# Causal masks as border rows and 64x64 triangles in half-row matmuls, a hinted loop, and layer norms on GpSimd, in a six-stage macaron block

### What does this kernel compute?

```python
x = x + 0.5 * ffn(layernorm(x))              # silu gate, hidden 384
x = x + mla(layernorm(x))                    # causal, 16 heads of 8 channels
x = x + 0.5 * ffn(layernorm(x))
x = x + 0.5 * kmoe_pair(layernorm(x))        # Kronecker experts, top 2 of 64
x = x + window_attention(layernorm(x))
x = x + 0.5 * kmoe_pair(layernorm(x))

# mla:
attn = einsum('bqhd,bkhd->bhqk', q, k) * scale
attn = where(tril(ones((T, T))), attn, -inf)
out = einsum('bhqk,bkhd->bqhd', softmax(attn), v)   # then @ Wo + bo
```

### What was edited?

- Score and mask matmuls. In place of an identity matmul over all 128 rows for each 128x128 diagonal block, a border row (a spare slot of q and k in DRAM, -1e24 where the key lies in the upper half of its block and so on) is part of the scores product, and what is left of the mask is 64x64 triangles, added by matmuls over 64 rows each, one for each half of the array and each side, and for all diagonal blocks of a bank at once.
- The products with the values wait for the exponentials they read, not for the last of the step; a transpose and a GpSimd copy change places.
- The loop of eight steps is made with a hint on its jump back.
- The spare slots are stored batch by batch.
- The six norm stages are gone. GpSimd computes `mean` and `rstd` for groups of 8 or 16 tokens while the stage before (or, for the first, the same stage) is still running; `x` is loaded in eight pieces.
- The router weights are loaded in the second ffn, and `out` is stored piece by piece in the last block.

```diff
-                for j, kb, c, n in EXP_UNITS[u]:
+                outs = [out[:, SEQ * e:SEQ * e + SEQ] for e in range(2)]
+                for nth, (j, kb, c, n) in enumerate(EXP_UNITS[u]):
                     for e in range(2):
                         half = slice(HALF * e, HALF * e + HALF)
-                        nc.tensor.matmul(out[:, SEQ * e + c:SEQ * e + c + n], KS[par][half, 2 * g + j, kb * P:(kb + 1) * P],
-                                         qx[half, j, kb * P:SEQ], start=True, stop=False)
-                    for e in range(2):
-                        mm = nc.tensor.matmul(out[:, SEQ * e + c:SEQ * e + c + P], identb[:, :], mask_k[:, :],
-                                              start=False, stop=True)
-                mm.then_inc(exp_mm, 1)
+                        nc.tensor.matmul(outs[e][:, c:c + n], KS[par][half, 2 * g + j, kb * P:(kb + 1) * P],
+                                         qx[half, j, kb * P:SEQ], start=(nth == 0), stop=False)
+                triangles(outs, [c for _, _, c, _ in EXP_UNITS[u]], tri_k, exp_mm)
+            def triangles(outs, blocks, tri, sem):
+                n, step = len(blocks), (blocks[-1] - blocks[0]) // P or 1
+                for side in range(2):
+                    for e in range(2):
+                        half = slice(HALF * e, HALF * e + HALF)
+                        into = outs[e].rearrange("p (n k) -> p n k", k=P)[:, blocks[0] // P:blocks[-1] // P + 1:step,
+                                                                          HALF * side:HALF * side + HALF]
+                        mm = nc.tensor.matmul(into, select[half, side, :], tri[half, :].unsqueeze(1).broadcast_to([HALF, n, HALF]),
+                                              start=False, stop=(side == 1))
...
                 if kb == 0:
-                    pe.wait_ge(exp_free, exps.done(i, k, "E4", 1))
+                if kb != 3:
+                    pe.wait_ge(exp_free, at(lambda s: exps.done(s - 1, ("E2", "E3", "E4")[kb])))
...
-            with eng.Fori(1, BATCH // 2 - 1) as i:
+    with nc.Fori(1, BATCH // 2 - 1, engines=[eng.engine], hint_back_edge=True) as i:
...
-            for n, dram in enumerate((q_dram, k_dram)):
-                act.dma_start(dram[:, SPARE:SLOTS, :].rearrange("r s (b t) -> r (s b) t", t=SEQ),
-                              spare[n][:, :].unsqueeze(1).broadcast_to([P, (SLOTS - SPARE) * BATCH, SEQ]))\
-                  .then_inc(spare_stored, 16)
+                    sp.dma_start(dram[:, SPARE:SLOTS, bass.ds(b * SEQ, SEQ)], spare[n][:, :, :]).then_inc(parts_stored[k], 16)
+            nc.vector.tensor_scalar(spare[0][:, 1, :], column_no[:, :], border[:, 0:1], FAR, ALU.is_lt, ALU.mult)\
+              .then_inc(spare_made, 1)
+            nc.vector.tensor_scalar(spare[1][:, 1, :], column_no[:, :], border[:, 0:1], None, ALU.is_ge)\
+              .then_inc(spare_made, 1)
...
-            link(nc.vector.tensor_tensor(mean[:, :], even, odd, ALU.add))
...
-            nc.gpsimd.tensor_tensor(rstd[:, :], var[:, :], keep["half_neg"][:, :], ALU.pow).then_inc(rstd_ready, 1)
+def norm_scales(nc, keep, pool, r, n, counted, link, c, done, each=1):
...
+    nc.gpsimd.tensor_tensor(mean, ins[:, :, 1], ins[:, :, 4], ALU.add).then_inc(link, 1)
+    nc.gpsimd.tensor_tensor(diff, ins[:, :, 1], ins[:, :, 4], ALU.subtract).then_inc(link, 1)
+    nc.gpsimd.tensor_tensor(var, ins[:, :, 2], ins[:, :, 5], ALU.add).then_inc(link, 1)
+    linked(3)
...
+    nc.gpsimd.tensor_tensor(rstd, var, const("half_neg"), ALU.pow).then_inc(done[0], 1)
...
-            sp.dma_start(out.rearrange("b (g r) d -> (b g) r d", r=RUN), keep["x"][:, :, :]).then_inc(stored, 16)
+                for c in range(NS):
+                    sp.wait_ge(S["x_done"], c + 1)
+                    sp.dma_start(rows[:, c * TOKS:(c + 1) * TOKS, :], x[:, c * TOKS:(c + 1) * TOKS, :]).then_inc(S["stored"], 16)
```

More of the change, by code:

```diff
@@ L32 @@
 LAT = 32
+PIECE = 8
 class Stage:
@@ L94, in _ @@
         def _(sp):
-            sp.dma_start(keep["x"][:, :, :], a["L0_attn_x"].rearrange("b (g r) d -> (b g) r d", r=RUN))\
-              .then_inc(loaded_x, 16)
-            sp.wait_ge(loaded_x, 16)
+            rows = a["L0_attn_x"].rearrange("b (g r) d -> (b g) r d", r=RUN)
+            for n, sem in enumerate(keep["x_loaded"]):
+                sp.dma_start(keep["x"][:, n * PIECE:(n + 1) * PIECE, :], rows[:, n * PIECE:(n + 1) * PIECE, :])\
+                  .then_inc(sem, 16)
         @block.scalar
@@ L114, in _ @@
             nc.gpsimd.memset(keep["ident"][:, :], 0.0).then_inc(zeroed, 1)
-            nc.gpsimd.memset(keep["half_neg"][:, :], -0.5).then_inc(zeroed, 1)
-            pool.wait_ge(zeroed, 2)
+            for n, value in (("half_neg", -0.5), ("half", 0.5), ("quarter", 0.25), ("per_d", 1.0 / D), ("eps", EPS)):
+                nc.gpsimd.memset(keep[n][:, :], value).then_inc(zeroed, 1)
+            pool.wait_ge(zeroed, 6)
             nc.gpsimd.affine_select(out=keep["ident"][:, :], in_=keep["ident"][:, :],
@@ new lines, with cols, const, linked @@
+NORM_LINKS = 9
+def norm_scales(nc, keep, pool, r, n, counted, link, c, done, each=1):
+    def cols(tile):
+        return tile[:, bass.ds(r, n)]
+    def const(name):
+        return keep[name][:, 0:1].broadcast_to([P, n])
+    def linked(v):
+        pool.wait_ge(link, NORM_LINKS * c + v)
+        pass_waits(pool, done[1])
+    ins = keep["stats"][:, bass.ds(r, n), :]
+    mean, rstd = cols(keep["mean"]), cols(keep["rstd"])
+    diff, var = keep["diff"][:, 0:n], keep["var"][:, 0:n]
+    pool.wait_ge(counted, each * c + each)
+    pass_waits(pool, done[1])
+    if not isinstance(c, int) or c > 0:
+        pool.wait_ge(done[0], c)
+        pass_waits(pool, done[1])
+    nc.gpsimd.tensor_tensor(mean, ins[:, :, 1], ins[:, :, 4], ALU.add).then_inc(link, 1)
+    nc.gpsimd.tensor_tensor(diff, ins[:, :, 1], ins[:, :, 4], ALU.subtract).then_inc(link, 1)
+    nc.gpsimd.tensor_tensor(var, ins[:, :, 2], ins[:, :, 5], ALU.add).then_inc(link, 1)
+    linked(3)
+    nc.gpsimd.tensor_tensor(mean, mean, const("half"), ALU.mult).then_inc(link, 1)
+    nc.gpsimd.tensor_tensor(diff, diff, diff, ALU.mult).then_inc(link, 1)
+    nc.gpsimd.tensor_tensor(var, var, const("per_d"), ALU.mult).then_inc(link, 1)
+    linked(6)
+    nc.gpsimd.tensor_tensor(diff, diff, const("quarter"), ALU.mult).then_inc(link, 1)
+    nc.gpsimd.tensor_tensor(var, var, const("eps"), ALU.add).then_inc(link, 1)
+    linked(8)
+    nc.gpsimd.tensor_tensor(var, var, diff, ALU.add).then_inc(link, 1)
+    linked(9)
+    nc.gpsimd.tensor_tensor(rstd, var, const("half_neg"), ALU.pow).then_inc(done[0], 1)
@@ L219, in split_tables, with load_routers, ffn @@
     return load, split
-def ffn(nc, keep, name, a=None, tab=None):
+def load_routers(sp, keep, a, tab):
+    loaded = keep["routers_loaded"]
+    sp.dma_start(tab["router_up"][:, :, :], a["L1_ffn_W_up"].rearrange("e (t d) -> e t d", t=TOKS)).then_inc(loaded, 16)
+    for h in range(2):
+        sp.dma_start(tab["router_down"][:, :, h, :], a["L1_ffn_W_down"].rearrange("e (h o p) -> e h o p", h=2, p=UO)[:, h])\
+          .then_inc(loaded, 16)
+        sp.dma_start(tab["bias_rows"][:, h, :], a["L1_ffn_bias_up"].rearrange("(o p) -> o p", p=UO)).then_inc(loaded, 16)
+    sp.dma_start(tab["bias_down"][:, :], a["L1_ffn_bias_down"].partition_broadcast(P)).then_inc(loaded, 16)
+    sp.dma_start(tab["scale_up"][:, :], a["L1_ffn_scale_up"].partition_broadcast(P)).then_inc(loaded, 16)
+    sp.dma_start(tab["scale_down"][:, :], a["L1_ffn_scale_down"].partition_broadcast(P)).then_inc(loaded, 16)
+def ffn(nc, keep, name, a=None, tab=None, first=False):
     x, ident = keep["x"], keep["ident"]
@@ L242, in _, with norm @@
                 load(sp)
-            @block.gpsimd
-            def _(pool):
+                load_routers(sp, keep, a, tab)
+        @block.gpsimd
+        def _(pool):
+            if tab:
                 split(pool)
+            for n in range(AT + GROUPS):
+                norm_scales(nc, keep, pool, n % GROUPS * 2 * CH, 2 * CH, counted, norm_link, n, (scaled, pool_passed), 2)
+            pool.wait_ge(scaled, AT + GROUPS)
         @block.vector
         def _(dve):
-            def norm(c, k, ring=True):
+            def norm(c, k, ring=True, group=0):
                 if ring:
                     dve.wait_ge(turned, c - 1)
+                if first:
+                    dve.wait_ge(scaled, group + 1)
+                    pass_waits(dve, dve_passed)
                 for t in range(CH):
@@ L273, in stats, with first_stats @@
                 for t in range(CH):
-                    token_stats(nc, keep, c * CH + t)
+                    ins = token_stats(nc, keep, c * CH + t)
+                ins.then_inc(counted, 1)
+            def first_stats(c0, c1):
+                if first:
+                    for c in range(c0, c1):
+                        if c * CH % PIECE == 0:
+                            dve.wait_ge(keep["x_loaded"][c * CH // PIECE], 16)
```

(185 more changed lines are left out.)

367 lines of the change are left out of this document (162 added, 205 removed).

### What did one profiled run look like?

One profiled execution on the slowest core, in us unless ns is written; L12 is line 12 of the kernel. 1 busy time (PEld: TensorE's weight loads), 2 busy tenths in 40 slices (PEclk: granted clock), 3 DMA queues, 4 the chain that ended last, 5 costly groups with the idle time before them and its releaser, 6 DMA issues. The chain is left out here.

```text
span 3187.9 us, 84199 instructions
## 1 busy us (share of the span) xinstructions
PE 2459.4 (77%) x35174; PEld 1499.1 (47%) x35174; DVE 2174.8 (68%) x3564; ACT 1009.8 (32%) x1155; POOL 539.8 (17%) x645
## 2 busy tenths in 40 slices
PE   3957499999999996946888888854554578878885
PEld 2642134444444454534555555544554355555553
DVE  3545566556555637636887888758887678878884
ACT  1223145555555541212222222212210132312230
POOL 1015411111111127310000000034443100000000
PEclk9979789999999998967998999877777789989997
DMA  1007701111111102010000000000000000000001
GB/s 60 0 31 266 239 31 54 48 51 54 48 47 51 44 2 53 0 24 1 3 3 3 3 3 3 3 6 1 1 0 0 1 2 3 3 3 3 3 3 55
DMA packets 82048, 96.21 MB, mean 30 GB/s; under 512 B 9425, under 2 KB 76658, under 8 KB 80946
## 3 DMA queue, kind: packets, MB, share of 16 engines
q1 hardware_dynamic: 72402, 82.10, 8.1%
q10 hardware_dynamic: 9312, 9.04, 0.9%
HBM read 49.19 MB, written 41.94 MB: 29 GB/s over the span
## 5 line engine op out<-in xcount | busy, mean ns | idle before, releaser
L821 DVE TENSOR_REDUCE mlaa_mx<-mlaa_maxp 128x1 f32<-128x512 f32 (+2 forms) x640 | 412.6, 687 | 314.0 <-PE mlaa_maxp L961 314.0
L766 ACT ACTIVATE mlaa_probs<-mlaa_expp 128x1024 f32<-128x1024 f32 x320 | 327.3, 1024 | 252.2 <-PE mlaa_expp L942 249.3
L1499 DVE STREAM_TRANSPOSE moe_xsT<-moe_xn 32x1024 f32<-32x1024 f32 x128 | 245.6, 1919 | 3.5
L1318 PE MATMUL moe_z<-moe_Bu,moe_xsT 64*64 64x64 f32 x4096 | 176.7, 247 | 85.0 <-DVE moe_xsT L1499 75.4
L1722 ACT COPY moe_hR<-moe_hT 64x2048 f32<-64x2048 f32 x64 | 240.3, 3755 | 0.9
L1318 PEld LDWEIGHTS moe_z<-moe_Bu,moe_xsT 64*64 64x64 f32 x4096 | 158.1, 159 | 151.7 <-issue 151.7
L1670 POOL TENSOR_TENSOR moe_ratio<-euler,moe_gap 128x1 f32<-128x1 f32 x32 | 17.6, 549 | 1248.7 <-DVE moe_gap L1556 1248.7
L1706 ACT ACTIVATE moe_hT<-moe_y 128x512 f32<-128x512 f32 x128 | 76.4, 597 | 453.3 <-PE moe_y L1338 453.3
L1879 PE MATMUL window_oT<-ident,window_weighed 128*128 128x128 f32 x768 | 103.7, 305 | 146.0 <-DVE window_weighed L2083 146.0
L980 PE MATMUL mlaa_sump<-mlaa_probs,mlaa_v_aug 128*32 128x512 f32 (+3 forms) x2048 | 193.7, 452 | 0.2 <-ACT mlaa_probs L766 0.2
L958 PE MATMUL mlaa_maxp<-mlaa_KS,mlaa_QS 64*128 64x512 bf16 (+3 forms) x1024 | 164.1, 317 | 36.7 <-POOL mlaa_v_aug L861 21.6
(11 more groups left out here) (275 smaller groups left out, 4569.1 us busy)
## 6 DMA issues: line engine op xcount, KB each, us to landing
mlaa_QS<-mla_q SPq DMA_DIRECT2D x64, 256.0 KB, 2.7
mlaa_KS<-mla_k SPq DMA_DIRECT2D x64, 256.0 KB, 2.9
mla_q<-mlap_qpart SPq DMA_DIRECT2D x16, 384.0 KB, 2.6
mla_k<-mlap_kpart SPq DMA_DIRECT2D x16, 384.0 KB, 3.1
x<-in_L_attn_x SPq DMA_DIRECT2D x1, 4096.0 KB, 12.5
mla_q<-mlap_qspare ACTq DMA_DIRECT2D x1, 4096.0 KB, 13.7
mla_k<-mlap_kspare ACTq DMA_DIRECT2D x1, 4096.0 KB, 25.3
mla_q<-mlap_qpart SPq DMA_DIRECT2D x16, 256.0 KB, 2.8
```

Source lines behind the costliest of these rows:

```text
L766: nc.scalar.activation(probs[k % 2][:, u, :], exp_ps[exps.slot(k, name)][:, :], ACT.Exp)\
L821: nc.vector.tensor_reduce(out, max_ps[maxs.slot(k, f"M{u}")][:, :].rearrange("p (n k) -> p n k", n=n), AX.X, ALU.max).then_inc(max_free, 1)
L1318: mm = nc.tensor.matmul(z_ps[u % 2][rows, n % 8, :], xsT[rows, n, :, :].rearrange("p k i -> p (k i)"), Bu[rows, n, :], start=True, stop=True)
L1499: nc.vector.transpose(xsT[dst:dst + 32, :, k, :].rearrange("j n i -> j i n"), xn[src:src + 32, :, :].rearrange("n t (c j) -> n (t c) j", j ...
```

### How long did it take before?

| what | value |
|---|---|
| time, median of 3 | 3196.12 us (3195.55 to 3197.2) |
| the profiled execution: its time, its span | 3189.63 us, 3187.9 us |
| TensorE matmuls (PE) busy | 2459.4 us, 77% |
| TensorE weight loads (PEld) busy | 1499.1 us, 47% |
| VectorE (DVE) busy | 2174.8 us, 68% |
| ScalarE (ACT) busy | 1009.8 us, 32% |
| GpSimd (POOL) busy | 539.8 us, 17% |
| granted TensorE clock, mean | 0.885 |
| attention stage (first and last access of `maxp`) | 377.5 to 1171.7 us |
| PE busy in 700 to 1340 us | 591.39 of 640 us, clock 0.95 |

### What did the forecast say?

TensorE was taken to set the pace in attention, at about 11.5 us a step; masks 135, jump 25, norms 77, store 8 and router loads 12 sum to 257 us off 3196: 2939 us, range 2870 to 3010.

### Did it help?

Run time went down by 9.9%.

The changed kernel takes 2878.64 us (median of 4 runs, 2875.87 to 2881.28) against 3196.39 us before: a ratio of 0.9006, with a 95% interval of 0.899 to 0.9021. The profiled execution has a span of 2874.0 us, 313.9 less than before.

The account below looks back on a forecast made before the run.

Parts of the forecast that it names:

- The mis-sized term: Attention's masks on TensorE: 3.5 us a step falls to 1.2 to 1.4, so 2.1 us saved, 135 us over 64 steps.
- The jump back: Attention's loop: the hint hides most of the 3.36 us jump and slower step behind it; six or seven jumps give about 25 us.
- The norms, with the router loads: Six serial norm stages done in groups: 27 us for the first, 10 for each other; router loads hidden in the ffn, 12.
- case for a slower kernel: Attention's 40 small matmuls at 0.11 us, 4.4 us a step; GpSimd's power delays expert and window stages: about 3210 us, chance 0.03.
- The store at the end: The output's store lies open for 11.5 us at the kernel's end; 8 of them go.
- The spare slots, stored batch by batch: Projection: storing by batch raises its traffic and may cost what its earlier start gains: zero.

### Why was the prediction right, and where a term was mis-sized?

Direction and mechanism held, and 2879 us lies inside the forecast's 2870 to 3010. It was 60 us off the likeliest value of 2939.

- The main cause. The kernel went from 3196 to 2879 us because TensorE paces attention and its step there (four heads, 64 steps in all) fell from 11.5 to 7.9 us. With the old full-array masks alone put back, all else as changed, it took 3089.9 us: 211 of the 318 us are the masks.
- The mis-sized term. The forecast gave the masks 3.5 us a step and thought that 1.2 to 1.4 of it would stay, since short matmuls would be held by their weight loads: 2.1 us, 135 us in all. The masks measured 211 us. It priced the mask matmuls alone, at 0.22 us a pair. But the price sat in the changes between full-array masks and half-array scores, nearly half of it on the scores' side: an unchanged pair of 64x512 score matmuls fell from 0.32 to 0.23 us. Weight loads cost nothing that shows: four triangles of 64 columns, two side by side, take 0.05 us, the time of their columns, and triangles padded to the old column count, 40 matmuls a step, took 2929.7 us, where 20 full-array matmuls with as many columns took 3008.6. So of the 211 us, 81 come from masking once for each bank, 79 from leaving the full array, and 51 from streaming half the columns.
- The total was 60 us off the likeliest value although this one term was 76 us short: the norms brought some 20 us less than forecast and hid that much of it.
- The jump back. Forecast 25 us for six or seven jumps, measured 20.6: the kernel without the hint took 2899.3 us. The argument was right, a gap of 3.3 to 3.9 us and slow matmuls behind it, but the trace has five such jumps, 0.8 to 1.3 us of each gap stays with the hint, and a gap of 2.7 us appears where the hinted loop ends. With the old masks, everything else of the change saves 25 us in attention, from 799.5 to 774.5.
- The norms, with the router loads. Forecast 27 us for the first norm and 62 for the other five and the loads. The stretches of the two traces give 28.4 and 41.4. The forecast left a tail of 3 to 4 us where a stage had been. In front of the window block 5.7 us are left of 14.5, so that stage is worth 8.8 us and not 10. What is missing is mostly in the first expert block, which got 5.7 us longer where it should have been 8.8 shorter. There the norm operations on GpSimd pushed an addition of 2.36 us onto VectorE's scaling of the gates, which then took 2.38 us instead of 0.3; with the norm operations moved behind the addition the kernel took 2871.7 us against 2881.0 beside it. The rest of the missing 14.5 us stays open. The forecast had this kind of loss only in its case for a slower kernel, and gave the likely case none.
- The store at the end. Forecast 8 us; 3.0 us instead of 11.5 remain behind its issue.
- The spare slots, stored batch by batch. Forecast zero. The stretch in which `x` is turned, up to the projection's first product, is 6.0 us shorter, and from there to attention's first score it is 9.8 us longer, 3.6 of these behind the projection's last product: the last store is issued 2.1 us later behind it, and the first score now waits for VectorE to make the triangles and their selector. While the projection runs (200 to 318 us after, 244 to 356 before) the DMA moved 276 GB/s after and 266 before, at shares of 0.83 and 0.79, and TensorE's granted clock was 0.91 against 0.95; which of the two lengthened it wasn't tried.
- The second expert block, in which neither kernel computes a norm and the arithmetic is the same, was 7 us shorter beyond the store. Nothing was run for that.
- The way to a slower kernel was 40 small matmuls a step at 0.11 us each. Four triangles of 64 columns took 0.05 us together, and four padded to 128 columns 0.11.
- Not tried: what the earlier start of the products with the values is worth. With the old masks the step is the old 11.45 us in spite of it, so it is nothing there; with the short step nobody looked.

### What carries over to other kernels?

Between matmuls on halves of TensorE's array, keep everything in halves: here each change of shape cost about 0.11 us, so going to the full array and back cost twice what the pair of mask matmuls between took by its columns, and a trace shows this as a longer time from the neighbour's start to the next start, not as a gap. When an operation is moved to an idle engine, look at what it pushes back on that engine, and at which VectorE instruction then runs beside it. A norm taken off the serial path is worth its whole stage only where the receiving engine has nothing else that must come at its time.

### What did the runs show of the hardware?

- A change between matmuls over 128 rows and over 64 rows cost 0.106 us, from 12 such changes a step and 81.4 us over 64 steps. A change from 128 to 32 columns at 128 rows cost as much: a pair of mask matmuls holds TensorE for 0.22 us in front of it and for 0.12 in front of a matmul of its own shape. Two matmuls on different halves ran side by side: four of 64x128 took 0.11 us, and four 128-column ones over the whole array 0.22.
- VectorE's 128x64 scaling took 2.38 us instead of 0.3 while GpSimd added two tensors in SBUF, and ended 0.06 us behind it. Its tensor-by-tensor products with PSUM and its transposes took 0.65 and 1.05 us beside GpSimd's smaller operations, as they do elsewhere in the trace. The Trainium skill, "SBUF — State Buffer", section Who interferes with whom, says that VectorE and GpSimd share one pair of SBUF ports, that it is an exclusive lock, and that a `tensor_scalar` from SBUF to SBUF can enter a mode that needs it; the later instruction then waits for the whole of the earlier one. The 2.38 us agree with it.
- GpSimd's power took 10.56 us for 64 columns, 1.64 for 8 and 0.70 for 2.
- The gap of 3.3 to 3.9 us at an unhinted jump of a loop with some 950 matmuls is followed by a few us at the lower clock level (64x512 pairs at 0.61 us; granted clock 0.50 from 582.5 to 586 us without the hint); the hinted gap of 0.8 to 1.3 us is not, nor is the one of 2.7 us at the loop's end (granted clock 1.00 from 843 to 850 us). With steps of 10 us or more the hinted jump left no such gap.
